# Turning both adjacency matrices of a pair on VectorE

**Trace summary.** One profiled execution on the slowest core, in us unless ns is written; L12 is line 12 of the kernel. 1 busy time (PEld: TensorE's weight loads), 2 busy tenths in 40 slices (PEclk: granted clock), 3 DMA queues, 4 the chain that ended last, 5 costly groups with the idle time before them and its releaser, 6 DMA issues.

```text
span 481.3 us, 8413 instructions
## 1 busy us (share of the span) xinstructions
PE 449.6 (93%) x2898; PEld 359.1 (75%) x2898; DVE 384.1 (80%) x1213; ACT 221.4 (46%) x421; POOL 287.8 (60%) x402
## 2 busy tenths in 40 slices
PE   8688899999999999999999999999999999998890
PEld 5357568977699678987689677987689776995590
DVE  2587857987799798987799788987799878966766
ACT  3245467335753558326753358325754248403011
POOL 1144856555874769645894668646894559645522
PEclk9899999999999999999999999999999999999987
DMA  8969200920069001930059001950049001000012
GB/s 189 191 171 227 52 1 9 245 55 1 28 157 167 0 2 44 230 79 1 11 153 187 1 0 46 202 107 0 3 131 211 10 0 45 1 1 1 0 33 56
DMA packets 50799, 36.67 MB, mean 76 GB/s; under 512 B 5705, under 2 KB 42822, under 8 KB 50758
## 3 DMA queue, kind: packets, MB, share of 16 engines
q1 hardware_dynamic: 50758, 36.15, 35.6%
HBM read 31.94 MB, written 4.19 MB: 75 GB/s over the span
## 4 chain that ended last, share of the span: by engine, by line
PE 72%; DVE 17%; issue 4%; DMA 2%; POOL 1%; SPq 1%; ACT 0%; POOLq 0%; DVEq 0%; ACTq 0%
PE bank L672 12%; PE bank L530 10%; PE bank L583 10%; PE bank L550 9%; PE bank L615 5%; PE bank L817 4%; PE bank L592 3%; DVE hT L1201 3%; PE bank L567 3%; PE bank L684 3%; PE bank L648 3%; PE bank L558 3%; DVE x L1206 3%; PE bank L523 2%; DMA adjR<-adj 2%
## 5 line engine op out<-in xcount | busy, mean ns | idle before, releaser
L615 PE MATMUL bank<-w,hT 128*128 128x128 f32 x512 | 65.0, 278 | 3.8 <-ACT hT L1007 3.8
L583 PE MATMUL bank<-aggT,w 128*128 128x512 f32 x128 | 61.8, 606 | 3.9 <-DVE hT L1224 3.2
L615 PEld LDWEIGHTS bank<-w,hT 128*128 128x128 f32 x512 | 61.3, 194 | 4.4 <-ACT hT L1007 4.4
L530 PE MATMUL bank<-adjT,x1s 128*128 128x512 f32 (+2 forms) x144 | 61.3, 547 | 3.1 <-DVE x1s L1415 3.1
L672 PE MATMUL bank<-vs,adjT 128*128 128x128 f32 x512 | 61.6, 276 | 0.0
L1007 ACT ACTIVATE hT<-hT,rmsc 128x512 f32<-128x512 f32 x64 | 42.6, 713 | 36.9 <-DVE hT L1201 36.9
L672 PEld LDWEIGHTS bank<-vs,adjT 128*128 128x128 f32 x512 | 59.6, 193 | 0.0
L1668 POOL TENSOR_TENSOR x1b<-x,bl 128x512 f32<-128x512 f32 x16 | 27.9, 1742 | 36.3 <-DVE x L1410 36.3
L960 ACT ACTIVATE hT<-bank,b1c 128x512 f32<-128x512 f32 x56 | 40.6, 724 | 14.9 <-PE bank L583 14.9
L550 PE MATMUL bank<-adjT,xin 128*128 128x384 f32 (+2 forms) x192 | 47.4, 392 | 0.0
L1201 DVE TENSOR_TENSOR hT<-hT,bank 128x512 f32<-128x512 f32 x64 | 41.1, 672 | 0.7 <-PE bank L602 0.7
(11 more groups left out here) (154 smaller groups left out, 1000.1 us busy)
## 6 DMA issues: line engine op xcount, KB each, us to landing
adjR<-adj SPq DMA_DIRECT2D x32, 256.0 KB, 8.4
adjn_both<-adj SPq DMA_DIRECT2D x32, 256.0 KB, 7.7
adjn_both<-adj SPq DMA_DIRECT2D x7, 1024.0 KB, 5.8
xin<-x SPq DMA_DIRECT2D x8, 256.0 KB, 6.6
xin<-x SPq DMA_DIRECT2D x32, 64.0 KB, 6.1
out<-yout SPq DMA_DIRECT2D x8, 256.0 KB, 2.3
out<-yout SPq DMA_DIRECT2D x32, 64.0 KB, 1.8
adjn_both<-adj SPq DMA_DIRECT2D x2, 512.0 KB, 4.9
```

Source lines behind the costliest of these rows:

```text
L530: last = mm(bank[3 + s][:, lo * P:hi * P], x1s[r][s][:, j, :], adjT[r][s][:, j, lo * P:hi * P], start=(j == 0), stop=(j == NB - 1))
L583: mm(hidden_bank(s, k)[:, :], w1[:, k * P:(k + 1) * P], aggT[s][:, :], start=True, stop=True).then_inc(hid_ps, 1)
L615: last = mm(b[:, i * P:(i + 1) * P], hT[s][:, k, i * P:(i + 1) * P], w2[:, k, :], start=(k == 0 and i == 0), stop=(k == HB - 1 and i == NB ...
```

**Timings so far.**

| | us |
|---|---|
| median of 3 runs | 483.5 (482.11 to 484.58) |
| the profiled execution's own time | 483.27 |
| its span, first to last instruction | 481.3 |
| TensorE matmul busy | 449.6 (93%) |
| VectorE busy | 384.1 (80%) |
| ScalarE busy | 221.4 (46%) |
| GpSimd busy | 287.8 (60%) |

**Task.**

```python
# x: (16, 512, 128), adj: (16, 512, 512), float32
# layer 0
neighbor_sum = jnp.einsum('bnm,bmd->bnd', adjacency, x)
agg = epsilon * x + neighbor_sum
h = jnp.einsum('bnd,dh->bnh', agg, W1) + b1
h = jax.nn.silu(_rmsnorm(h, rms_weight))
out = jnp.einsum('bnh,hd->bnd', h, W2) + b2
...
# layer 1
d_inv_sqrt = (jnp.sum(adj, axis=-1) + 1e-05) ** (-0.5)
adj_norm = d_inv_sqrt[..., :, None] * adj * d_inv_sqrt[..., None, :]
support = jnp.einsum('bni,io->bno', x, weight)
return jnp.einsum('bnm,bmo->bno', adj_norm, support) + bias
...
# layer 2 acts on the first 25 nodes, in five groups of joints
# layer 3
d_out = jnp.sum(adj, axis=1)
d_in = jnp.sum(adj, axis=2)
s_out = jnp.where(d_out != 0, jax.lax.rsqrt(d_out), 0.0)
s_in = jnp.where(d_in != 0, jax.lax.rsqrt(d_in), 0.0)
A_norm = s_out[:, :, None] * adj * s_in[:, None, :]
L = eye[None, :, :] - A_norm
neighbor = jnp.einsum('bij,bjf->bif', L, xn)
pre = xn @ W_self + neighbor @ W_neigh
return jax.nn.softplus(pre)
...
x = _layernorm(x + layer(x, adj), axis=-1)   # after each layer
```

**Change tried.** From the second pair on both slots come as runs into two `adjR` buffers and VectorE turns both; TensorE transposes both slots of the first pair and none after it. ScalarE's column sums follow each turn. The queue issues the next pair's runs and x as soon as this pair's turns are done, and the rows once degrees and row sums are done. Nodes of both slots (from the second pair on) lie in the order that slot 1 had. Slot 1's row sums move behind the layer-1 residual, in two halves around the joints' degrees, and the first pair's stage is put in a new order. The normalised x of layer 0 is written in place.

The loads and stores on the SyncE queue, cut:

```diff
-        adjR = sb("adjR", [P, RUNS, P])
+        adjR = two("adjR", [P, RUNS, P])
...
-        x1 = two("x1", [P, NB, D])
+        x1 = r0
...
-        EARLY = 2
...
+        def landed(q, h):
+
+            return 16 + 16 * QB * h if q == 0 else 16 * QB * (h + 1)
...
-            def load_runs(q, g):
+            def load_runs(q, s, g):
                 for a in range(QB):
-                    sp.dma_start(adjR[part(a), :, :], runs(g, a)).then_inc(run_in[q], 16)
...
+
+            def load_x(q, s, g):
                 for a in range(QB):
-                    sp.dma_start(xin[q][1][part(a), :, :], rows(x, g, a)).then_inc(x_in[q][1], 16)
...
-            def load_rows(q, g):
+                    sp.dma_start(xin[q][s][part(a), :, :], rows(x, g, a)).then_inc(x_in[q][s], 16)
...
+            def load_rows(q, s, g):
                 for a in range(QB):
-                    sp.dma_start(adjn[1][part(a), :, :], rows(adj, g, a)).then_inc(adj_in[q][1], 16)
-
-            def load(q, g):
-                sp.dma_start(adjn[0][:, :, :], graph(adj, g)).then_inc(adj_in[q][0], 16)
-                sp.dma_start(xin[q][0][:, :, :], graph(x, g)).then_inc(x_in[q][0], 16)
-                load_runs(q, g + 1)
-                load_x1(q, g + 1)
-                load_rows(q, g + 1)
+                    sp.dma_start(adjn[s][part(a), :, :], rows(adj, g, a)).then_inc(adj_in[q][s], 16)
...
+                sp.dma_start(adjn[1][:, :, :], graph(adj, 1)).then_inc(adj_in[0][1], 16)
                 sp.dma_start(w1[:, :], l0_w1).then_inc(w1_in, 16)
                 sp.dma_start(b1c[:, :], l0_b1.rearrange("(k p) -> p k", p=P)).then_inc(w1_in, 16)
-                load_runs(0, 1)
-                load_x1(0, 1)
+                sp.dma_start(xin[0][1][:, :, :], graph(x, 1)).then_inc(x_in[0][1], 16)
                 sp.dma_start(con[:, P:], consts[:, P:]).then_inc(con_in, 16)
-                load_rows(0, 1)
...
-            sp.wait_ge(deg_ps, 1)
-            sp.wait_ge(rowsum_sb, 3)
-            sp.wait_ge(turn_sb, 1)
-            load(1, 2)
...
             def store(g, pair, s):
                 sp.wait_ge(y_sb, 4 * (2 * pair + s + 1))
...
-            def load_and_store(t, q):
-
-                sp.wait_ge(ahA_sb, t)
-                load(q, 2 * t)
-                for s in range(2):
-                    store(2 * t - 4 + s, t - 2, s)
-
-            for t in range(2, PAIRS):
-                load_and_store(t, t % 2)
+                if pair == 0:
+                    sp.dma_start(graph(out, g), yout[s][:, :, :]).then_inc(y_out[s], 16)
+                    return
+                for a in range(QB):
+                    sp.dma_start(rows(out, g, a), yout[s][part(a), :, :]).then_inc(y_out[s], 16)
+
+            for t in range(PAIRS):
+                n, q = t + 1, (t + 1) % 2
+                if n < PAIRS:
+                    if t:
+                        sp.wait_ge(turn_sb, 2 * t)
+                    for s in range(2):
+                        load_runs(q, s, 2 * n + s)
+                    for s in range(2):
+                        load_x(q, s, 2 * n + s)
+                    sp.wait_ge(deg_ps, t + 1)
+                    sp.wait_ge(rowsum_sb, 3 * t + 3)
+                    for s in range(2):
+                        load_rows(q, s, 2 * n + s)
+                if t >= 2 and n < PAIRS:
+                    for s in range(2):
+                        store(2 * t - 4 + s, t - 2, s)
```

TensorE, cut:

```diff
-                def transpose_adjacency(j):
-
-                    if j == 0 and first:
+                def transpose_adjacency(s, j):
...
-                    if j == (NB // 2 if first else 0):
-                        pe.wait_ge(adj_in[q][0], 16 * h + 16)
-                    if j >= 2:
-                        pe.wait_ge(adjT_sb, 4 * t + j - 1)
-                    elif three:
-                        pe.wait_ge(tz_sb, 2 * t - 3 + j)
-                    elif two_ and j == 0:
-                        pe.wait_ge(ahA_sb, t)
-                    elif two_:
-                        pe.wait_ge(norm_sb, 8 * t)
+                    if s == 0 and j == NB // 2:
+                        pe.wait_ge(adj_in[0][0], 16)
+                    if s == 1 and j == 0:
+                        pe.wait_ge(adj_in[0][1], 16)
+                    if s or j >= 2:
+                        pe.wait_ge(adjT_sb, 4 * s + j - 1)
                     for i in range(NB):
-                        last = tp(bank[j % 2][:, i * P:(i + 1) * P], adjn[0][:, i, j * P:(j + 1) * P], ident)
+                        last = tp(bank[j % 2][:, i * P:(i + 1) * P], adjn[s][:, i, j * P:(j + 1) * P], ident)
                     last.then_inc(tr_ps, 1)
...
+                    if first:
+                        pe.wait_ge(adjT_sb, 4 * s + j + 1)
                     elif j == 0:
-                        pe.wait_ge(turn_sb, t + 1)
+                        pe.wait_ge(turn_sb, 2 * t - 1 + s)
+                    if s and j == 0 and three:
+                        pe.wait_ge(tz_sb, 2 * t - 3)
+                    elif s and j == 0 and two_:
+                        pe.wait_ge(ahA_sb, t)
...
-                early = EARLY if isinstance(t, int) and t == 1 else 0
-                for j in range(early):
-                    transpose_adjacency(j)
...
                     if first:
                         pe.wait_ge(con_in, 16)
-                    pe.wait_ge(adj_in[q][1], 16 * QB * (h + 1))
+                    for s in range(2):
+                        pe.wait_ge(adj_in[q][s], landed(q, h))
+                    if three:
+                        pe.wait_ge(tz_sb, 2 * t - 2)
+                    elif two_:
+                        pe.wait_ge(norm_sb, 8 * t)
...
                 if first:
                     for j in range(NB):
-                        transpose_adjacency(j)
+                        transpose_adjacency(0, j)
                         if j == 1:
                             keep_busy(1, NODES // 2)
                     for j in range(NB):
                         neighbours0(0, j)
+                    for j in range(NB):
+                        transpose_adjacency(1, j)
                     diagonal0(0)
+                    pe.wait_ge(adjT_sb, 2 * NB)
+                    neighbours0(1, 0)
                     for k in range(HB):
                         hidden(0, k)
-                    for j in range(NB):
+                    degrees()
+                    for j in range(1, NB):
                         neighbours0(1, j)
                     diagonal0(1)
-                    degrees()
                     sum_squares(0)
                 for j in range(NB):
-                    if one and not first and early + j < NB:
-                        transpose_adjacency(early + j)
                     if one and two_:
                         neighbours1(1, j)
...
                 if one:
-                    if not first:
-                        joint_transposes()
+                    joint_transposes()
...
-                if one and not first:
+                if one:
                     joint_gather()
...
-                    joint_transposes()
                     project0(0, 2)
                     spread_rms(1)
                     project0(0, 3)
-                    joint_gather()
```

ScalarE, cut:

```diff
-                def adjacency(js=range(NB)):
-
+                def adjacency(s):
+
+                    for j in range(NB):
+                        act.wait_ge(tr_ps, 4 * s + j + 1)
+                        A(adjT[0][s][:, j, :], bank[j % 2][:, :], ACT.Identity,
+                          accum_out=sums[0][:, 1, s, j:j + 1]).then_inc(adjT_sb, 1)
+
+                def column_sums(s, js=range(NB)):
+
+                    act.wait_ge(turn_sb, 2 * t - 1 + s)
                     for j in js:
-                        act.wait_ge(tr_ps, 4 * t + j + 1)
-                        A(adjT[q][0][:, j, :], bank[j % 2][:, :], ACT.Identity,
-                          accum_out=sums[q][:, 1, 0, j:j + 1]).then_inc(adjT_sb, 1)
-
-                def column_sums(js=range(NB)):
-
-                    act.wait_ge(turn_sb, t + 1)
-                    for j in js:
-                        unread = wide((pre + vs)[j][:, :, :]) if t == 0 else sqT[1][:, j, :]
-                        A(unread, adjT[q][1][:, j, :], ACT.Identity,
-                          accum_out=sums[q][:, 1, 1, j:j + 1]).then_inc(colsum_sb, 1)
+                        A(sqT[s][:, j, :], adjT[q][s][:, j, :], ACT.Identity,
+                          accum_out=sums[q][:, 1, s, j:j + 1]).then_inc(colsum_sb, 1)
...
-                    if s and t:
-                        act.wait_ge(colsum_sb, 4 * t + 4)
+                    if t:
+                        act.wait_ge(colsum_sb, 8 * t)
...
-                early = EARLY if isinstance(t, int) and t == 1 else 0
-                adjacency(range(early))
+                if t == 0:
+                    adjacency(0)
                 if one and two_:
                     neighbours1(0)
-                if one:
```

(135 more changed lines are left out.)

**Outcome.** New time over old: 0.9722, so faster.

| | before | after |
|---|---|---|
| median, us | 484.04 (482.11 to 486.22, 4 runs) | 470.74 (469.3 to 471.76, 4 runs) |
| ratio, 95% interval | | 0.9722 (0.9671 to 0.9773) |
| profiled execution, us | 483.27 | 471.76 |
| its span, us | 481.3 | 469.7 |
| TensorE matmul busy, us | 449.6 | 439.6 |

The kernel is 2.8% faster, 13.3 us by the medians and 11.6 us by the two profiled spans.

What follows compares the result with a forecast made beforehand. The prediction took TensorE to set a middle pair's pace. Six pairs by 1.6 us (9.6), the second pair's 0.9 and the first pair's 0.5 made 11 us saved: 472.5 us, range 468.0 to 478.0.

Steps and rivals of the forecast that it cites:

- TensorE sets the pace of a middle pair, and the change takes 1.76 us out of it: Middle pair on TensorE: a chain of 54.82 us loses four blocks of transposes at 0.44 us each, 1.76 us a pair.
- VectorE has room for the second turn, with almost nothing to spare, so 1.6 us a pair survive: Pair's head on VectorE: one more 2.30 us transpose lands where it waits 2.46 and 1.47 us; 1.6 us a pair saved.
- the time of 497 us, the strongest way that the prediction saw to the other side: VectorE ends the waits in every pair, six added turns cost 13.8 us, nothing returns; slower by over 0.5%: chance 0.08.
- Loads go out earlier and have half a pair to land: Loads for the next pair: issued earlier than before, with half a pair to land; no separate time was given.
- The first pair gains 0.5 us and the second 0.9: First pair: 0.5 us from VectorE's ended 6.10 us stand, against added transposes; second: 0.9, two blocks having stood in idle time.
- Each of six pairs saves 1.6 us: Six pairs, counted apart from the first and second: 1.6 us saved in each, 9.6 us together.

**Why the prediction was right, and where its sum was not.**

The time fell from 484.04 to 470.74 us; 472.5 was forecast, in a range from 468 to 478. **The main cause is that 16 transposes a pair, 1.75 us, left TensorE's chain.** With them put back on TensorE and read by nobody, and nothing else of the change undone, the kernel took 483.91 us and a middle pair 54.88 us instead of 53.13.

- *TensorE sets the pace of a middle pair, and the change takes 1.76 us out of it.* Right. The pair's period went from 54.82 to 53.13 us.
- *VectorE has room for the second turn, with almost nothing to spare, so 1.6 us a pair survive.* Right in what survives: 1.69 in each of four middle stages. The room was larger than forecast. The prediction had VectorE reach its squares 0.1 us ahead of ScalarE; in the trace it waits 0.47 us there (ahead of the squares of the hidden rows), and 0.92 ahead of the second graph's layer-1 residual before that. With a third turn (2.27 us) the period grew by only 0.76 and the kernel took 478.89 us, so about 1.5 us of room is left after the change, less than one more turn. This is also why the time of 497 us, the strongest way that the prediction saw to the other side, did not come: it needed VectorE to end the waits of every pair.
- *Loads go out earlier and have half a pair to land.* Right, and necessary. In a pair from 259.93 to 313.06 us they are issued from 268.3 us on and the transfers are done by 296; with the loads issued as late as before, the kernel took 518.08 us and VectorE stood 7.0 to 7.7 us a pair for rows.
- *The first pair gains 0.5 us and the second 0.9.* Both terms were mis-sized. TensorE is through with the first pair's work 4.14 us earlier (42.32 against 46.46 us). From there to the start of the third stage the changed kernel takes 0.11 us longer, so the second pair gained nothing: 4.03 us together, where 1.4 were counted. For the second pair the prediction took two of its four blocks of transposes to stand in idle time; what the other two gave was used up in the same wait, as TensorE stands 3.15 us there for the normalised rows of the second graph, against 1.55 before. Part of that is a wait of VectorE for a load, which the prediction had named as possible and not sized:

```profile
45.08 2.29 DVE L1088 TENSOR_REDUCE sums<-adjn_both 128x4 f32<-128x2048 f32 x1 [0.58 <-DMA adjn_both<-adj]
```

  For the first pair it looked only at TensorE's stand of 3.17 us for VectorE, and took it off against the added transposes. It missed what the clock did behind that stand. In the kernel before, the same 12 matmuls take, for the first and the second graph:

```profile
9.10 2.77 PE L550 MATMUL bank<-adjT,xin 128*128 128x384 f32 x12
...
20.63 4.23 PE L550 MATMUL bank<-adjT,xin 128*128 128x384 f32 x12
```

  The granted clock was 0.55 to 0.60 from 20 to 24 us and 0.50 from 34 to 36; in the changed kernel's trace its mean over the first 42.3 us was 1.00. With constants multiplied on TensorE through that stand in the kernel before, the 12 took 2.76 us and the second stage began 1.69 us earlier. The size of this gain is that of one trace: in three other runs that keep the changed first pair, the second stage begins at 43.25, 43.23 and 41.66 us, and in the two later ones the clock was 0.50 from 32 to 34 us, so the change does not rule such a fall out.
- *Each of six pairs saves 1.6 us.* Not the third stage: it saved 0.17 us, because its clock was at 0.50 from 130 to 132 us and 0.66 from 132 to 134. Nor was all of it kept at the end: at the last stage's second group of layer 1 the changed kernel is 12.65 us ahead (434.55 against 421.90), at VectorE's last instruction 12.04 (its ends are 477.74 and 465.70), and at the end of the span 11.6. The last 0.44 lies behind VectorE's last result, where slot 0's store now goes out in four pieces too and the queue issues the last store later; this is read from the queue's rows and was not run by itself. The 0.6 before it lies in a last stage where each kernel had a stretch at the lower clock (0.64 from 424 to 428 us after, 0.50 from 458 to 460 before).

In sum: 4.03 up to the third stage, six stages by 1.69, less 1.51 and less 1.05 are 11.6 us, against 1.4 and 9.6 forecast. The total came out near the forecast partly by luck: a surplus of 2.6 us in the first two pairs and two losses of 2.6 together, none of which it held, were about as large.

What stays open: of the 4.03 us up to the third stage, the clock's part is shown only by the kernel with the filled stand (1.69 us); the rest (slot 1 arriving whole, degrees and first rows of slot 1 drawn forward) is read from the trace and was not run by itself. Nor does any run settle how much of a gain in the first pair lasts: in the kernel with the filled stand the third stage took 1.55 us longer and the whole 482.34 us, as before. The transposes put back cost 13.2 us by the medians, 1 us more than seven pairs by 1.75; where that lies is not settled.

**What to carry to other kernels.**

Work can go from the engine that sets the pace to another one even when that other is 80% busy and slower at it, if it lands where that engine waits: read the waits of one stage, not the busy share, and follow the later instructions to see which wait closes first. Then check what the move asks of the loads: here the same two turns with late loads made the kernel 35 us slower than it was before the change. To prove such a cause, put the removed work back as work that nobody reads; and read a gain in a stage with the lower clock as provisional until the whole kernel has kept it.

**What the runs showed of the hardware.**

- TensorE's granted clock fell to 0.50, the lower level, in a middle stage of four kernels, in a stretch in which TensorE's records show it busy throughout: 130 to 132 us in the changed kernel, 134 to 136 in the one with the transposes put back and in the one with the filled stand, 294 to 296 in the one with the third turn. Three of these stages took 1.51 to 1.55 us longer than others of the same kernel or of the kernel before; the fourth took 2.22 longer, 0.79 of it a wait for VectorE. The trace before the change has no such fall in a middle stage, but two in the first pair, at 20 to 24 and 34 to 38 us. The Trainium skill, in "TensorE: Matmul & The Clock Gate", section "Why this matters for your kernels", advises against idle gaps between bursts of matmuls. The first pair's fall, behind a 3.17 us stand, agrees with that; the one in the third stage of the changed kernel did not follow a stand of that kind, the last before it being 0.25 us.
- Sixteen float32 transposes of 128 x 128 cost TensorE's chain 1.75 us, 0.11 us each, and VectorE turns the same 512 x 512 in 2.27 to 2.31 us. The Trainium skill, in "VectorE: DVE Perf Modes", section "The three transpose paths", has VectorE transpose blocks of 32 x 32 only, which agrees with loads that bring runs of 32 rows here. Its prices for one 128 x 128 in bf16 (390 ns on TensorE, 311 on VectorE) would put VectorE ahead; in this kernel's traces, in float32 and sixteen in a row, TensorE's transposes cost less, and the measurement decides.
